# Landing waits of an expert block's rows taken by another engine and only where tiles meet, and the last output projection moved behind the first block

## The edit

SyncE takes the waits of the puts: for each block it reads the value to wait for, waits for the landings and raises a semaphore `m_go`, on which the put waits; after that it issues the load of block j + 6. The value to wait for is computed anew: the last put must have landed only at the first block of an expert whose tiles reach up to a tile that the last block of the expert before also holds (`put_waits`, on VectorE, 1 partition). The last output projection and its sums of squares go behind block 0 on TensorE; its sums are turned into bank 7. On VectorE the first weights are fetched ahead of an addition of the input, `put_waits` is computed behind the activation of block 0, and the last mean square and the last addition come one block earlier. The arithmetic of the output is the same.

```diff
+            def let_go(g, w):
+                j = R8 * g + w
+                if from_(j, 1):
+                    before_ = sp.value_load(put_wait[0:1, bass.ds(j, 1)], min_val=16, max_val=16 * (LIST // R8 + 1))
+                    if from_(j, 2):
+                        sp.wait_ge(m_out[(w - 2) % R8], 16 * (g + 2 if w >= 2 else g + 1))
+                    sp.wait_ge(m_out[(w - 1) % R8], before_)
+                sp.sem_inc(m_go, 1)
             def load_block(g, w):
-                if from_(g, 1):
-                    sp.wait_ge(m_out[w], 16 * (g + 1))
                 j = R8 * g + w
                 sp.dma_start(xin[w], sorted_v[j]).then_inc(m_in[w], 16)
+            def moe(g, w):
+                j = R8 * g + w
+                let_go(g, w)
+                if from_(j, 2) and before(j, BLOCKS - R8 + 2):
+                    load_block(g + 1 if w >= 2 else g, (w - 2) % R8)
             for w in range(R8):
                 load_block(0, w)
             write_rows(QUADS - 2)
             write_rows(QUADS - 1)
-            rolled(sp, BLOCKS, R8, 0, R8, load_block, done=R8)
+            sp.wait_ge(r_put, 1)
+            rolled(sp, BLOCKS, R8, R8, R8, moe)
             results_out(sp)
...
-            gp.wait_ge(r_put, 1)
             bound = gp.to_reg(N - 1)
@@ -516,10 +535,7 @@
             def put(j):
                 g, w = j // R8, j % R8
-                if j >= 1:
-                    before_ = gp.value_load(put_wait[0:1, j:j + 1], min_val=16, max_val=16 * (LIST // R8 + 1))
-                    gp.wait_ge(m_out[(j - 2) % R8], landed(j - 2))
-                    gp.wait_ge(m_out[(j - 1) % R8], before_)
+                gp.wait_ge(m_go, j + 1)
                 gp.wait_ge(m_yo, j + 1)
...
             moe(0, 0)
             squares(QUADS - 1)
+            copy_square_rows(QUADS - 1)
             moe(0, 1)
-            copy_square_rows(QUADS - 1)
             moe(0, 2)
             rolled(act, BLOCKS + 1, R8 + 1, 2, R8, moe, done=3)
...
-                link(ve_.tensor_tensor(be[0:1, 0:BLOCKS - 1, 0], bn[0:1, 1:], bn[0:1, 0:BLOCKS - 1], ALU.not_equal))
-                ve_.scalar_tensor_tensor(out=put_wait[:, 1:], in0=be[0:1, 0:BLOCKS - 1, 0], scalar=16.0,
+            def put_waits():
+                end, begin, _, blocks, block_end = (t[0:1] for t in en[0:5])
+                at, high, low, start = (t[0:1] for t in meet)
+                within = be[0:1, 0:TILES].rearrange("p t e -> p (t e)").rearrange("p (e t) -> p e t", e=E)
+                def tile_of(found, n):
+                    link(ve_.tensor_tensor(within, n.unsqueeze(2).to_broadcast([1, E, TILES]), upto[0:1], ALU.is_ge))
+                    link(ve_.tensor_reduce(found, within, AX.X, ALU.add))
+                link(ve_.tensor_scalar(high, end, -float(P), None, ALU.add))
+                link(ve_.tensor_tensor(at, begin, high, ALU.min))
+                link(ve_.tensor_scalar(at, at, float(P - 1), None, ALU.add))
+                tile_of(high, at)
+                link(ve_.scalar_tensor_tensor(out=at, in0=blocks, scalar=float(P), in1=begin,
+                                              op0=ALU.mult, op1=ALU.add))
+                link(ve_.tensor_scalar(at, at, -float(P), None, ALU.add))
+                tile_of(low, at)
+                link(ve_.scalar_tensor_tensor(out=start, in0=block_end, scalar=1.0, in1=blocks,
+                                              op0=ALU.add, op1=ALU.subtract))
+                link(ve_.tensor_tensor(at[:, 1:E], high[:, 1:E], low[:, 0:E - 1], ALU.is_ge))
+                link(ve_.tensor_tensor(at[:, 1:E], at[:, 1:E], start[:, 1:E], ALU.mult))
+                link(ve_.tensor_scalar(at[:, 1:E], at[:, 1:E], -1.0, None, ALU.add))
+                link(ve_.tensor_tensor(be[0:1, :, 1:E], block_no[:, :].unsqueeze(2).to_broadcast([1, BLOCKS, E - 1]),
+                                       at[:, 1:E].unsqueeze(1).to_broadcast([1, BLOCKS, E - 1]), ALU.is_equal))
+                link(ve_.tensor_reduce(opens_j[0:1], be[0:1, :, 1:E], AX.X, ALU.max))
+                ve_.scalar_tensor_tensor(out=put_wait[:, 1:], in0=opens_j[0:1, 1:], scalar=16.0,
                                          in1=put_base[:, 0:BLOCKS - 1], op0=ALU.mult, op1=ALU.add).then_inc(r_put, 1)
...
+            def first_weights():
+                ve_.wait_ge(r_off, 1)
+                ve_.wait_ge(wts_moe, 16 * (2 + HC))
+                ve_.wait_ge(s_xs, CT * QUADS)
+                for v in range(2):
+                    ve_.memset(w12[v][:, :, HID:], 0.0)
+                fetch(0, 0)
+                fetch_w3(0, 0)
+                fetch(0, 1)
...
                     state_step(q, 1)
                 else:
+                    expert_offsets()
                     mean_square(r, w)
-                    expert_offsets()
+                    first_weights()
                     add_input(r, w)
             rolled(ve_, QUADS + 1, 4, 1, 2, scan, done=1)
...
             gate(QUADS - 1, 1)
             activate(0, 1)
             fetch_w3(0, 1)
+            put_waits()
+            mean_square(QUADS - 1, 1)
             moe(0, 2)
-            mean_square(QUADS - 1, 1)
+            add_input(QUADS - 1, 1)
             moe(0, 3)
-            add_input(QUADS - 1, 1)
             rolled(ve_, BLOCKS + 1, 4, 1, R8, moe, done=4)
...
+            def out_projection(r):
+                pe.wait_ge(v_yg, r + 1)
+                pe.wait_ge(r_wo, 1)
+                if from_(r, 1):
+                    pe.wait_ge(v_out, r)
+                if fixed(r) and r == QUADS - 1:
+                    pe.wait_ge(m_xg, 2)
+                else:
+                    pe.wait_ge(v_bw, r + 2)
+                for m in range(Q):
+                    for h in range(HEADS):
+                        t = pe.matmul(bank[4][:, P * m:P * m + P], yg[:, h, P * m:P * m + P], w_out[:, h, :],
+                                      start=(h == 0), stop=(h == HEADS - 1))
+                t.then_inc(p_O, 1)
...
-                if fixed(j) and j == 3:
-                    pe.wait_ge(v_ms, QUADS)
                 pe.transpose(bank[2][:, 0:P], xin[w][:, 0:D], ident[:, :]).then_inc(m_T, 1)
...
+                    first_hidden(g, w)
+                    second_hidden(g, w)
                 if from_(j, 1):
...
+                    expert_out(g, w)
             moe(0, 0)
-            moe(0, 1)
-            scan(QUADS // 2, 1)
+            out_projection(QUADS - 1)
+            square_rows(QUADS - 1)
+            first_hidden(0, 1)
+            turn_squares(QUADS - 1)
+            second_hidden(0, 1)
+            expert_out(0, 1)
             rolled(pe, BLOCKS + 1, 3, 2, R8, moe, done=2)
```

More of the change, by code:

```diff
@@ L146, in build @@
         state = [[sb(f"state{b}{k}", [P, P]) for k in range(2)] for b in range(BATCH)]
-        WORK = 19968
+        WORK = 20480
         work = sb("work", [P, WORK])
@@ L184, in build @@
         bn = carve([BLOCKS])
+        upto = carve([E, TILES])
+        meet = [carve([E]) for _ in range(4)]
+        opens_j = carve([BLOCKS])
         split = used[0]
@@ L287, in build @@
         r_put = sem("put_waits_ready")
+        m_go = sem("expert_rows_may_go")
         block = ctx.enter_context(nc.Block())
@@ L894, in _ @@
             link(ve_.tensor_copy(VT[1].rearrange(flat), bank[7][:, 0:E * TILES]))
-            link(ve_.tensor_tensor_scan(VT[2].rearrange(flat), VT[1].rearrange(flat), VT[1].rearrange(flat), 0.0,
+            link(ve_.tensor_tensor_scan(upto.rearrange(flat), VT[1].rearrange(flat), VT[1].rearrange(flat), 0.0,
                                         ALU.add, ALU.bypass))
-            last = VT[2][:, :, TILES - 1]
+            last = upto[:, :, TILES - 1]
             link(ve_.tensor_copy(en[0], last))
@@ L907, in _ @@
                                           op0=ALU.mult, op1=ALU.subtract))
-            link(ve_.tensor_tensor(VT[2], VT[2], VT[1], ALU.subtract))
+            link(ve_.tensor_tensor(VT[2], upto, VT[1], ALU.subtract))
             link(ve_.tensor_tensor(VT[2], VT[2], wide(en[5], E, TILES), ALU.add))
@@ L963, in mean_square @@
                     ve_.wait_ge(g_rms, r - 1)
-                ve_.tensor_scalar(ms[w], bank[2][:, HEADS * P:HEADS * P + Q], 1.0 / DI, RMS_EPS, ALU.mult, ALU.add).then_inc(v_ms, 1)
+                ve_.tensor_scalar(ms[w], bank[7 if fixed(r) and r == QUADS - 1 else 2][:, HEADS * P:HEADS * P + Q], 1.0 / DI, RMS_EPS, ALU.mult, ALU.add).then_inc(v_ms, 1)
             def add_input(r, w):
@@ L974, in add_input, with fetch, fetch_w3 @@
                 o_.then_inc(v_out, 1)
+            offs = []
+            def fetch(g, w):
+                j = R8 * g + w
+                v = w % 2
+                if w % 2 == 0:
+                    n = min(2, BLOCKS - j) if fixed(j) else 2
+                    _, offs[:] = nc.values_load_multi_w_load_instructions(
+                        expert_off[0:1, bass.ds(R8 * g + w, n)], engines=[mybir.EngineType.DVE],
+                        min_val=0, max_val=(E - 1) * EW,
```

(64 more changed lines are left out.)

## What the kernel has to compute

```python
x = L0_attn_u                     # 2 x 2048 x 128
xn = _layernorm(x, axis=-1)
# Mamba-2: projection, convolution, scan over the sequence, then
yn = yg * rsqrt(mean(yg * yg) + 1e-5) * norm_w
mamba = einsum('ble,de->bld', yn, out_proj_w)
# experts
top_vals, top_idx = top_k(xt @ gate_w.T, 2);  top_w = softmax(top_vals)
h1 = einsum('nc,ehc->enh', xt, w1);  h2 = einsum('nc,ehc->enh', xt, w2)     # hidden 341
expert_out = einsum('enh,ech->enc', silu(h1) * h2, w3)
out = x + mamba + einsum('ne,enc->nc', route, expert_out)
```

## Baseline

| | before |
|---|---|
| median of 3 runs | 345.08 us (343.96 to 347.43) |
| profiled execution, its own time | 344.86 us |
| its span | 343.1 us |
| TensorE busy (matmul) | 301.3 us, 88% |
| VectorE busy | 258.3 us, 75% |
| ScalarE busy | 177.9 us, 52% |
| GpSimd busy | 229.2 us, 67% |
| puts (line 525) | 71, 1621 ns each, 44.0 us of GpSimd idle ahead of them, 18.8 us of it until an earlier put had landed |
| TensorE between 260 and 290 us | busy 30.00 us of 30.00, 267 matmuls |
| TensorE between 320 and 343 us | busy 12.32 us of 23.00 |
| a put from issue to landing | 3.4 us (median) |
| a load of a block from issue to landing | 2.0 us (median) |

### Profiler output for the unedited kernel

The page is one execution under the profiler, slowest core; times in us unless marked ns, Lnnn a source line. Parts: engine busy times, 40 slices in busy tenths (PEclk is TensorE's granted clock), DMA queues, the critical chain, the costliest instruction groups (busy, mean ns, idle before and its releaser), DMA issues. The chain is left out here.

```text
span 343.1 us, 8103 instructions
## 1 busy us (share of the span) xinstructions
PE 301.3 (88%) x2360; PEld 249.9 (73%) x2360; DVE 258.3 (75%) x612; ACT 177.9 (52%) x436; POOL 229.2 (67%) x208
## 2 busy tenths in 40 slices
PE   0668988889999998998799897999999999999970
PEld 0433434557767676776589896999999999999960
DVE  8968996999998999999747564766666676767630
ACT  2763767476685856755134443444444444444430
POOL 7764643787785767667213756686886868688684
PEclk9996998999999999999999999999999999999996
DMA  7999112143341514323401534444352535345240
GB/s 224 291 371 410 54 37 77 47 110 79 100 127 38 132 38 132 93 69 103 101 2 39 66 49 56 60 56 65 49 75 41 76 48 69 51 57 74 41 48 3
DMA packets 44646, 31.37 MB, mean 91 GB/s; under 512 B 6629, under 2 KB 41293, under 8 KB 44621
## 3 DMA queue, kind: packets, MB, share of 16 engines
q0 software_dynamic: 13568, 13.26, 21.2%
q1 hardware_dynamic: 28877, 16.77, 18.9%
q10 hardware_dynamic: 2176, 1.05, 1.1%
HBM read 13.59 MB, written 15.84 MB: 86 GB/s over the span
## 5 line engine op out<-in xcount | busy, mean ns | idle before, releaser
L525 POOL DMA_INDIRECT out<-work x71 | 115.1, 1621 | 44.0 <-DMA out<-work 18.8
L1339 PE MATMUL bank<-work 128*128 128x128 f32 x852 | 115.5, 276 | 1.9 <-DVE work L1055 1.0
L1339 PEld LDWEIGHTS bank<-work 128*128 128x128 f32 x852 | 106.8, 192 | 2.8 <-ACT work L702 1.2
L494 POOL DMA_INDIRECT sorted_rows<-rows,dest x64 | 70.8, 1107 | 28.1 <-issue 18.2
L1364 PE MATMUL bank<-xnT,work 128*128 128x128 f32 x426 | 59.2, 275 | 0.6 <-ACT work L721 0.6
L1073 DVE TENSOR_TENSOR work<-bank,work 128x384 f32<-128x384 f32 x71 | 39.5, 556 | 24.2 <-PE bank L1339 22.8
L721 ACT ACTIVATE work<-bank,work 128x128 f32<-128x128 f32 x71 | 26.1, 368 | 58.7 <-PE bank L1364 58.7
L803 DVE SCALAR_TENSOR_TENSOR work<-work,w_conv 128x512 f32<-128x512 f32 x72 | 53.6, 785 | 0.7 <-ACT work L580 0.2
L1364 PEld LDWEIGHTS bank<-xnT,work 128*128 128x128 f32 x426 | 53.3, 192 | 0.7 <-issue 0.7
L1055 DVE COPY work<-w_exp 128x682 f32 x71 | 38.4, 541 | 15.7 <-issue 15.2
L713 ACT ACTIVATE work<-bank 128x384 f32<-128x384 f32 x71 | 34.9, 491 | 24.0 <-PE bank L1339 24.0
(11 more groups left out here) (155 smaller groups left out, 414.2 us busy)
## 6 DMA issues: line engine op xcount, KB each, us to landing
sorted_rows<-work POOLq DMA_DIRECT2D x9, 520.0 KB, 10.1
work<-sorted_rows SPq DMA_DIRECT2D x71, 65.0 KB, 2.0
work<-ecum_rows SPq DMA_DIRECT2D x16, 128.0 KB, 3.6
work<-work SPq DMA_DIRECT2D x16, 128.0 KB, 2.4
out<-acc SPq DMA_DIRECT2D x16, 128.0 KB
w_exp<-in_w1T SPq DMA_DIRECT2D x1, 1364.0 KB
w_exp<-in_w2T SPq DMA_DIRECT2D x1, 1364.0 KB
out<-work POOLq DMA_INDIRECT x71, 3.4
```

What stands on the lines that cost most here:

```text
L494: gp.indirect_dma_start(out=sorted_rows, out_offset=bass.IndirectOffsetOnAxis(ap=dest[:, s, r:r + 1], axis=0), in_=rows[:, r, :], in_offse ...
L525: gp.indirect_dma_start(out=token_rows, out_offset=bass.IndirectOffsetOnAxis(ap=xin[w][:, D + 1:D + 2].bitcast(U32), axis=0), in_=yo[w], i ...
L1339: t = pe.matmul(to[:, P * k:P * k + P], weights[:, P * k:P * k + P], x, start=True, stop=True)
```

## Timing with the edit

New time over old: 0.9839, so faster.

| | before | changed |
|---|---|---|
| median | 344.88 us (343.96 to 347.43, 4 runs) | 340.28 us (339.88 to 340.59, 4 runs) |
| ratio | | 0.9839, 95% interval 0.9801 to 0.9877 |
| span of the profiled execution | 343.1 us | 338.3 us |
| end of the last matmul | 332.88 us | 329.97 us |
| start of the last put | 337.23 us | 332.42 us |

What follows compares the result with a forecast made beforehand. It took TensorE's 2.13 us a block as the pace, with GpSimd's puts falling behind through seven waits at changes of expert. Sum: 3.7 + 3.3 + 0.9 - 0.3 = 7.6 us, giving 337.5 us, range 333.5 to 342.5.

Steps and rivals of the forecast that it cites:

- The last put would start 0.6 us behind the last matmul: End of the kernel: without seven waits of about 2.0 us GpSimd keeps up with TensorE; 3.7 us less.
- Load stalls: TensorE in the expert stage: late puts free input tiles late; 3.3 of 4.1 us of waiting for loads goes.
- First weights ahead of the addition: Start of the experts: first weights before the input addition take about 0.9 us off TensorE's idle 1.05 us.
- The computation of the waits fills an idle stretch: VectorE from 172 us: 4 us of small operations fill most of a 3.13 us idle stretch, costing perhaps 0.3 us.
- The last addition and the first put 2 us earlier: Start of the experts: output projection ahead of block 1 starts both about 2 us earlier, counting only through the stalls.
- The way to the other side: Puts hanging on SyncE: over 0.4 us per landing makes GpSimd fall behind, 347 us; slower by over 1% 0.06.

Runs made afterwards that it cites:

- second profile: The changed kernel again, unedited, beside the kernel before with only the seven waits taken out, on the same chip: 339.05 us, ratio 0.9854.

## Looking back

### Why the prediction was right, and where it missed

The main cause of the gain is the seven landing waits at changes of expert that went: taken out of the kernel before alone, they bring 344.11 to 340.26 us, 3.9 us of the 4.6 to 5.1 us that the whole change brought (344.88 to 340.28, and in a second comparison 344.11 to 339.05). Put back into the changed kernel, they take it to 342.18 us. In the traces TensorE takes 134.5 us from block 9 to block 70 in the kernel before, and 130.4 to 130.6 us in each kernel without these waits. That part of the prediction was right: no neighbouring blocks of two experts share a tile here, GpSimd had fallen behind TensorE through these waits, and late puts (a put is GpSimd's DMA that adds a block to the output) also held loads back. The prediction was 337.5 us, a gain of 7.6, with a range of 333.5 to 342.5 that holds the 340.28 us; 3.0 us of the gain did not come. From TensorE's first turning of rows, where the expert stage starts, to the last put the first profile is 5.8 us shorter: 4.0 us on TensorE behind block 9, 2.0 us behind block 70, and 0.2 us lost ahead of block 9. The stage started 1.0 us later in that profile, so its span is 4.8 us shorter. Point by point:

- *The last put would start 0.6 us behind the last matmul instead of 4.3, worth 3.7 us.* It starts 2.45 us behind, worth 1.9; in a second profile 1.56 us, worth 2.8. The 0.6 us could not be had. The outputs of the last two blocks come 1.4 us apart on TensorE, because no further block's products stand between them, and two puts start 1.86 us apart. In the first profile one more put, 68, waited 1.61 us for a landing.
- *Load stalls, 3.3 of 4.1 us.* 2.6 us went in the first profile, all of it in the second. The stall at block 8 (1.46 us left in the first profile) hangs on when the first put starts, and not on the waits at changes of expert. The waits cost TensorE about 1.2 us more than the recorded stalls behind block 9: 4.0 us went there, of which 2.8 us were stalls for loads.
- *First weights ahead of the addition, 0.9 us.* The idle time of 1.05 us fell to 0.37 us, 0.7 us less, but the step is worth more than that. The last gating on VectorE starts 1.79 us after the first turning instead of 3.26, and with the computation of the waits left out block 3 is turned 1.5 us earlier than before (9.05 against 10.59), also with the last projection in its old place (9.11). That points to the earlier weights, not the projection's order.
- *The computation of the waits fills an idle stretch and gives back 0.3 us.* This is the step that failed. The idle stretch was there: with the computation left out VectorE idles 3.10 us at that place. But the computation took 5.1 us and not 4, ran 1.75 us over the stretch's end, and the weights of block 2 and the last mean square stand behind it. TensorE waits 1.59 us for the weights, block 3 is turned 1.7 us later than without the computation, and the gain of the earlier weights is gone at that point. With the computation left out the kernel takes 336.53 us; a kernel that has it, with GpSimd taking the waits, took 338.62 us in the same comparison, and the changed kernel 340.28 and 339.05 us in others. What it costs at the end hangs on the first put. Where the last results landed late with and without it, it is 2.1 us when block 70 is turned (155.76 against 153.70 us after the first turning). Where the first put of the changed kernel came as early as without it (15.19 and 15.21 us), it is 0.2 us (153.91), as without the computation TensorE loses its lead in waiting 1.14 us for block 8's load. So the traces account for 0.2 to 2.1 us of the 2.1 to 3.8 us between the medians; the rest stays open.
- *The last addition and the first put 2 us earlier.* The addition did start 2.1 us earlier (10.50 against 12.62 us after the first turning). Only part of that is the projection's order: in the kernels without the computation it starts at 11.14 us with the old order and at 8.83 us with the new one, so the order brings 2.3 us, the computation takes back 1.7, and the other 1.5 us are there in the old order too. The first put did not (17.01 against 16.93), as the results took 4.05 us to land; in the second profile they landed sooner and it did (15.19). The step from "issued earlier" to "landed earlier" had a spread as large as the gain.
- *The way to the other side, a hop over SyncE of over 0.4 us per landing.* It did not happen. With the waits back on GpSimd, and still the new and fewer ones, the kernel took 338.62 us. That is 0.4 and 1.7 us below the two measurements of the changed kernel, and its last put comes 0.8 us earlier in a trace with the same first put; a small cost over all 70 puts is likely, not shown.

For the computation's price the Trainium skill, page "VectorE: DVE Perf Modes", section "The TRN2 errata — SBUF-src ops pay a fixed extra latency per instruction", gives an fp32 `tensor_tensor` (N + 151) cycles at 0.96 GHz. The trace agrees: that is 0.42 us for 256 elements where it shows 0.41, and 0.17 us for 8 where it shows 0.15 to 0.16. An estimate from that page for all 16 operations, taking each by this formula, is 4.8 us; the trace has 5.1 us from the first to the end of the last.

The Trainium skill, page "DMA: Bandwidth & Descriptors", section "Rules for kernel authors", tells to wait for an earlier transfer's semaphore before an accumulating one touches the same bytes. No run here shows what happens otherwise; by that rule a wait may go only where two puts cannot meet in a row, which is what the computation decides.

### What to carry to other kernels

Where an engine with little slack (here 1.86 us a put against 2.12 us a block) serves a busier one, price each extra wait twice: at the end of the kernel, and in the buffers it frees late; the second part was 2.48 us at one block here and 0.38 us where the engine was less far behind. A wait that depends on data is made cheaper by computing when it is needed, but the computation must stand where nothing that the next stage needs is queued behind it. An idle stretch takes only as much work as it is long: here 5.1 us went into 3.1 us, and TensorE waited 1.59 us for what stood behind it. A lead of the busy engine can be lost again at a later wait that does not move with it, as at the load of block 8 here, so follow it up to that wait before it goes into the sum.

### What the runs showed of the hardware

A transfer of the last results (two of 128 KB) took between 1.8 and 4.1 us to land in otherwise like places, and a put from 2.7 to 5.1 us in the kernel before and 2.7 to 4.2 us in the changed one (median 3.4 in both). TensorE's granted clock fell to 0.50 of full just ahead of the expert stage in some profiled executions (162 to 166 us above) and not in others: it did so in one profile of the changed kernel and stayed at 1.00 there in the other. TensorE's steady interval of 2.12 us a block becomes 2.28 us once in eight blocks (behind blocks 25, 33, 41, 49 and 57 of the changed kernel), where the loops of the engines turn; the traces show no instruction for it.
